# Projection products ordered by part, and the two batch halves of B and C interleaved

## The edit

`project` goes through its twelve products by part (high with high for all four slices, then the weights' low part, then the activations' low part) instead of by slice. It is used for the hidden channels, the gate and everything before the loop. In the tails, `b_or_c` waits for both banks and sends each weight part against half 0 and half 1 in turn, in the old order of slices, so that the banks of the two halves are finished by the last two matmuls. `squares` comes behind all of C and not between its halves. VectorE's and ScalarE's programs are the same.

```diff
--- before.py
+++ after.py
@@ -436,8 +436,9 @@
 
                 n = 0
                 cols = slice(b * S, (b + 1) * S)
-                for a in range(KD):
-                    for w, h in ((wt[:, 0, a], HTh), (wt[:, 0, a], HTl), (wt[:, 1, a], HTh)):
+                for part, h in ((0, HTh), (1, HTh), (0, HTl)):
+                    for a in range(KD):
+                        w = wt[:, part, a]
                         last = pe.matmul(dst, w, h[:, a, cols], start=(n == 0), stop=(n == 3 * KD - 1))
                         n += 1
                 return last
@@ -609,14 +610,23 @@
                             n += 1
                     mm.then_inc(l_full["D"][m % 2] if hf else ys_used, 1)
 
-                def b_or_c(q, b):
-                    if b == 0:
-                        pe.wait_ge(wtb_lo, 2 * g + q + 3)
-                    if q == 0:
-                        ended("P", b)
-                    else:
-                        pe.wait_ge(l_free["P"][b], 2 * g + 1)
-                    project(psP[:, b], WTbc[:, q], b).then_inc(l_full["P"][b], 1)
+                def b_or_c(q):
+
+                    pe.wait_ge(wtb_lo, 2 * g + q + 3)
+                    for b in range(NB):
+                        if q == 0:
+                            ended("P", b)
+                        else:
+                            pe.wait_ge(l_free["P"][b], 2 * g + 1)
+                    n = 0
+                    for a in range(KD):
+                        for w, h in ((WTbc[:, q, 0, a], HTh), (WTbc[:, q, 0, a], HTl), (WTbc[:, q, 1, a], HTh)):
+                            for b in range(NB):
+                                mm = pe.matmul(psP[:, b], w, h[:, a, b * S:(b + 1) * S],
+                                               start=(n == 0), stop=(n == 3 * KD - 1))
+                                if n == 3 * KD - 1:
+                                    mm.then_inc(l_full["P"][b], 1)
+                            n += 1
 
                 def squares():
 
@@ -631,12 +641,10 @@
                     share(0, 1)
                     squares()
                 else:
-                    for b in range(NB):
-                        b_or_c(0, b)
+                    b_or_c(0)
                     share(0, 1)
-                    b_or_c(1, 0)
+                    b_or_c(1)
                     squares()
-                    b_or_c(1, 1)
                 for m in range(1, NT):
                     if m == 4 and not last:
```

## What the kernel has to compute

```python
def _L0_attn_ref(x, norm_w, in_proj_w, conv_w, conv_b, dt_bias, A_log, Dp, gnorm_w, out_proj_w):
    ...
    h = x * jax.lax.rsqrt(jnp.mean(x * x, axis=-1, keepdims=True) + EPS) * norm_w
    proj = jnp.einsum('bsd,od->bso', h, in_proj_w)
    gate = proj[..., :D_INNER]
    hBC = proj[..., D_INNER:D_INNER + CONV_DIM]
    dt = proj[..., D_INNER + CONV_DIM:]
    hBC = jax.nn.silu(causal_conv(hBC, conv_w, conv_b))
    hid = hBC[..., :D_INNER].reshape(b, s, H_M, P_M)
    B = hBC[..., D_INNER:D_INNER + G_M * N_M].reshape(b, s, G_M, N_M)
    C = hBC[..., D_INNER + G_M * N_M:].reshape(b, s, G_M, N_M)
    ...
    M = jnp.einsum('bcihn,bcjhn->bcijh', Ch, Bh) * jnp.transpose(L, (0, 2, 3, 4, 1))
    Y_diag = jnp.einsum('bcijh,bcjhp->bcihp', M, hc)
    ...
    yg = y * jax.nn.silu(gate)
    ...
    ygr = ygr * jax.lax.rsqrt(jnp.mean(ygr * ygr, axis=-1, keepdims=True) + EPS)
    y = ygr.reshape(b, s, D_INNER) * gnorm_w
    out = jnp.einsum('bsd,od->bso', y, out_proj_w)
    return residual + out
```

## The kernel as it stood

| what | value |
|---|---|
| time, median of three launches | 1683.75 us (1681.24 to 1685.96) |
| the profiled launch | 1685.03 us; its span in the trace 1682.9 us |
| TensorE busy (matmuls) | 1611.8 us, 96% |
| VectorE, ScalarE, GpSimd busy | 1225.8 (73%), 1094.7 (65%), 852.8 us (51%) |
| chain that ended last | TensorE 84%, VectorE 8%, issue 3%, ScalarE 2% |
| projection lines (`psP`, L441) in that chain | 44% |
| mean granted clock of TensorE | 0.987 |
| TensorE idle before the tail that starts at 240.55 us | 1.79 us |
| TensorE idle before the tail that starts at 1411.72 us | 1.76 us |

### Profiler output for the unedited kernel

The page is one execution under the profiler, slowest core; times in us unless marked ns, Lnnn a source line. Parts: engine busy times, 40 slices in busy tenths (PEclk is TensorE's granted clock), DMA queues, the critical chain, the costliest instruction groups (busy, mean ns, idle before and its releaser), DMA issues.

```text
span 1682.9 us, 35845 instructions
## 1 busy us (share of the span) xinstructions
PE 1611.8 (96%) x9728; PEld 1354.2 (80%) x9728; DVE 1225.8 (73%) x2301; ACT 1094.7 (65%) x2138; POOL 852.8 (51%) x557
## 2 busy tenths in 40 slices
PE   5779999999999999999999999999999999999998
PEld 3668888888788888888888887888888888888776
DVE  7668874788748885588747886488856887488855
ACT  2468862788538882588628884488726885388822
POOL 1317771377506763177614775067622775157810
PEclk9789999999999999999999999999999999999999
DMA  3043420344104440334204340143302442044301
GB/s 107 19 134 132 137 84 13 107 143 131 44 30 136 149 121 11 91 118 149 69 13 136 124 146 19 56 139 130 112 13 91 133 136 64 13 144 125 109 13 51
DMA packets 72536, 155.31 MB, mean 92 GB/s; under 512 B 9376, under 2 KB 25888, under 8 KB 72480
## 3 DMA queue, kind: packets, MB, share of 16 engines
q1 hardware_dynamic: 72480, 154.75, 29.4%
HBM read 152.09 MB, written 2.62 MB: 92 GB/s over the span
## 4 chain that ended last, share of the span: by engine, by line
PE 84%; DVE 8%; issue 3%; ACT 2%; DMA 1%; DVEq 0%; SPq 0%; POOL 0%; ACTq 0%; POOLq 0%
PE psP L441 44%; PE psD L607 18%; PE psD L577 6%; PE psX L584 5%; PE psX L554 4%; PE psX L533 3%; DVE scores L1137 1%; DVE C_T L1025 1%; DVE yg_split L1121 1%; DVE hidT L1025 1%; PE psX L625 1%; PE psD L481 1%; PE psR L449 1%; PE psP L471 1%; DMA chunk_decays<-chunk_decay 0%
## 5 line engine op out<-in xcount | busy, mean ns | idle before, releaser
L441 PE MATMUL psP<-hT_hi,wt_hid 128*128 128x512 f32 x1024 | 349.9, 403 | 2.1 <-DVE wt_hid L954 2.1
L607 PE MATMUL psD<-wo_hi,yg_split 128*128 128x512 f32 x1024 | 326.8, 394 | 19.2 <-DVE decay_in L1191 12.3
L441 PE MATMUL psP<-hT_hi,wt_gate 128*128 128x512 f32 x1024 | 333.4, 397 | 3.8 <-DVE hidT L1025 3.8
L812 ACT ACTIVATE scores<-scores,neg_cs_tok 128x128 f32<-128x128 f32 x1024 | 320.1, 393 | 0.8
L1025 DVE SCALAR_TENSOR_TENSOR hidT<-psP,conv_w,hidT 128x511 f32<-128x511 f32 (+2 forms) x384 | 287.3, 749 | 39.3 <-ACT hidT L671 15.8
L1320 POOL TENSOR_SCALAR_AFFINE_SELECT scores<-cs_rows 128x1024 f32<-128x1024 f32 x128 | 151.8, 1208 | 258.9 <-PE psD L577 208.5
L1342 POOL TENSOR_TENSOR hid_dt_decay<-hid_dt,decay_tok 128x384 f32<-128x384 f32 x128 | 104.5, 835 | 314.7 <-DVE hid_dt L1147 275.7
L788 ACT ACTIVATE yg_split<-yg 128x512 fp32r<-128x512 f32 x128 | 80.7, 631 | 269.7 <-PE psD L607 210.8
L607 PEld LDWEIGHTS psD<-wo_hi,yg_split 128*128 128x128 f32 x1024 | 193.6, 189 | 65.0 <-issue 17.0
L441 PEld LDWEIGHTS psP<-hT_hi,wt_gate 128*128 128x128 f32 x1024 | 193.9, 189 | 42.5 <-DVE hidT L1025 4.0
L441 PEld LDWEIGHTS psP<-hT_hi,wt_hid 128*128 128x128 f32 x1024 | 192.5, 188 | 40.4 <-issue 2.5
(11 more groups left out here) (156 smaller groups left out, 2790.0 us busy)
## 6 DMA issues: line engine op xcount, KB each, us to landing
cs_rows<-running_sums SPq DMA_DIRECT2D x128, 512.0 KB, 5.1
decay_rows<-running_sums SPq DMA_DIRECT2D x128, 192.0 KB, 3.3
raw_hid<-in_in_proj_t SPq DMA_DIRECT2D x66, 256.0 KB, 2.6
raw_gate<-in_in_proj_t SPq DMA_DIRECT2D x64, 256.0 KB, 5.5
wo_raw<-in_out_proj_t SPq DMA_DIRECT2D x64, 256.0 KB, 2.9
residual<-in_x SPq DMA_DIRECT2D x2, 1024.0 KB, 6.8
raw_b<-in_in_proj_t SPq DMA_DIRECT2D x8, 256.0 KB, 2.6
raw_c<-in_in_proj_t SPq DMA_DIRECT2D x8, 256.0 KB, 2.7
```

The source lines that it names most:

```text
L441: last = pe.matmul(dst, w, h[:, a, cols], start=(n == 0), stop=(n == 3 * KD - 1))
L607: mm = pe.matmul(psD[:, m % 2], y, w[:, kt], start=(hf == 0 and n == 0), stop=(hf == 1 and n == 11))
L812: last_i = act.activation(LM[:, h, b, c], LM[:, h, b, c], ACT.Exp, bias=nct[:, k, bass.ds(2 * t + h, 1)])
```

## Expected

TensorE, 96% busy, bounds the kernel. Seven tails at 5.1 us (4.1 of delay, about 1 for the clock) make 36 us, less a little given back, 33 us over 1683.7: 1717 us, range 1704 to 1731.

## Measured

The kernel now needs 3.5% more time.

The changed kernel takes 1743.0 us (1740.26 to 1745.37) against 1683.7 us: it is 59.3 us slower, a ratio of 1.0349 with a 95% interval of 1.0332 to 1.0366. The prediction had the direction, but the time lies above its range. The profiled launch has a span of 1743.6 us against 1682.9 us.

What follows compares the result with a forecast made beforehand.

Steps and rivals of the forecast that it cites:

- A product costs the same in the new orders: TensorE's products: 0.228 us each beside either neighbour, so ordering them by part was expected to bring nothing.
- The way to the other side: Some 3,400 projection products: 14 ns less each, 46 us in all, time near 1671 us; faster by over 0.3%: 0.06.
- The wait ahead of C: Tails, between B and C: C waits for both banks and starts near 257.0, not 253.3, 3.7 us of TensorE idleness.
- The wait behind C: Output products after C: start 8.3 us behind its end, not 6.0; with the delay ahead of C, 4.1 us per tail.
- The clock: Tails, after 3.7 us of TensorE idleness: low clock adds about 1 us per tail on average.
- A little that the following stage gives back: Stage following the tails: recovers a little of the 36 us lost, leaving 33 us.
- The place of the squares: Behind C: squares and two shares cover 7.1 of the 8.3 us until the next output products; no separate gain.

## Review

### Why the prediction had the direction right and the size wrong

**What cost the time.** In seven of the eight tails, B and C of the next group are projected into the same pair of banks, and a four-step filter on ScalarE and VectorE must read a bank of B before C may overwrite it. With the two halves interleaved, both banks of B are finished together, C waits for both filters, and TensorE stands still for 3.7 us per tail, 25.8 us in all; behind the wait its clock is at 1.2 GHz for a stretch, and from the first to the last start the products of C take 6.9 to 8.0 us per tail instead of 5.2. Putting C into free banks, so that it need not wait, brought the kernel from 1743.0 us to 1702.9 us, 40.1 of the 59.3 us. The other 17 us to 19 us come in the main from the same thing one step later: both filters of C now start behind the end of C, the output products that need the engines behind those filters wait 9.3 us longer in total, and the clock falls there too.

**A product costs the same in the new orders: right.** The prediction took the rate of 0.228 us per product as fixed. With the order by part alone the kernel took 1684.4 us against 1685.9, which is no difference, and the interleaved B products ran at the old rate (23 in 5.23 us). The way to the other side that it named, 14 ns less per product and with it 46 us less than forecast, about 1671 us, did not come.

**The wait ahead of C: right.** It was summed from one filter step on ScalarE, six on VectorE and a split to 3.7 us; it measured 3.70 us in the first tail and 25.8 us in seven. The run with B interleaved, but each half of C waiting for its own bank alone, had 5.4 us of it left: it is the wait for the second filter that makes most of this wait.

**The wait behind C: the mechanism right, one row left out.** The prediction let the next output products start 8.3 us behind the end of C, where it had been 6.0, and got 4.1 us of new delay per tail with the wait ahead of C. From the end of C it measured 9.4 us, of which 9.2 us are the chain from ScalarE's filter step on, against 5.9 us before. It has not only the other half's filter in it (2.45 us with its hand-offs) but also a split of the gated output, 0.68 us, which stands between the two filters in VectorE's program. The waits grew by 5.0 us per tail (35.1 / 7) and not 4.1: 6 us in all.

**The clock: the failed step.** It was entered with "about 1 us per tail", 7 us in all, taken from one tail of the kernel before that had lost 1.9 us behind a wait of 1.8 us. What the waits do not account for was 24.2 us, or 3.5 us per tail, and the granted clock in the tails accounts for 21.2 of it: it was low behind the wait ahead of C in all seven tails and behind the wait for the split in four. The run that shows it filled both waits with matmuls of no use: 168 more matmuls, worth 38.1 us at full clock, and the kernel went from 1743.0 us down to 1722.2 us, 36.3 us above the kernel before, so with the two waits filled, little was left but the filler's own time. The clock was full in all seven tails. The waits of before were no measure for the new ones. They are 1.8 us and 0.6 us, and behind the 1.8 us the clock was low in one tail of seven; the new ones are 3.7 and 1.9 us, the second some 15 us behind the end of the first. Both have a price: without the first, the second still brought low clock in five of seven tails, some 8 us beside the 9.2 us by which it had grown. Which of length, number and distance of the waits decides was not varied.

**"A little that the following stage gives back", 3 us: wrong.** Nothing came back in sum. From group to group the distance of the tails grew from 195.2 to 203.6 us, and 7 x 8.4 us is the whole loss. A likely reason, which no run isolates, is that TensorE is busy for nearly all of the loop between the tails, so what other engines gain in lead is of no use.

**The place of the squares** got no term of its own and only entered as cover for the wait behind C. Moved alone it made the kernel faster, 1678.1 us against 1684.4, in the main because the second half of C ends 1.7 us earlier and a wait of 0.6 us per tail goes, 3.9 us in all. Of the parts of the change it is the one that helps, and its few us do not show beside the loss of the interleave.

### What to carry to other kernels

Two accumulations that run one behind the other give the engines that read the first bank the whole time of the second; interleaved product by product they finish together, and whoever waits for both banks sees the full chain of readers. Interleave only where the next writer has other banks or where the readers are shorter than the work in between. And where TensorE is the bound, price a new wait at more than its length: here 35 us of waits cost 59 us, and the clock was most of the difference to the forecast (17 us of 26 us).

### What the runs showed of the hardware

More matmuls made the kernel faster: 168 of them, put where TensorE had waited, kept the granted clock at 2.4 GHz through the tails with B and C and saved 20.8 us net. Idle stretches of 1.9 us, with none of 3.7 us beside them, also brought low clock, in five of seven tails: the kernel with C in free banks lost 16.9 us with 9.2 us of added waits. A wait of 1.8 us stands some 24 us ahead of each of them, as it does in the kernel before, where the clock was low in one tail of seven.

Switching between two banks at every matmul, and changing the weights at every matmul instead of using them twice in a row, made no product dearer at 512 columns: starts stay 0.227 us apart.

The split on VectorE of 128 x 512 elements, 0.68 us as a rule, took 1.52 us at 272.46 us, beside a mask of 2.60 us on GpSimd that began at 272.33 us. The kernel before has the same pair, and it lies in the chain behind C in both kernels. The whole trace of the changed kernel bears the pairing out: the 23 of the 128 splits that ran beside a mask, a product or a sum of 128 x 1024 elements on GpSimd took 0.9 to 2.8 us, and the 105 others 0.7 us. With the squares moved alone, seven splits that had taken 0.9 us beside a mask ran without one beside them and took 0.7 us. No run took the GpSimd work itself away.
